# A two-layer decoder on one core: scan halves added by TensorE, keys and values of the second cross-attention made earlier, a new order of work

## The chip, the cores and the metric

The program runs on one core of a Trainium2 chip. The metric is the device time of one execution in microseconds (us). Four engines compute: TensorE (PE in the profile), VectorE (DVE), ScalarE (ACT) and GpSimd (POOL); SyncE (SP) issues most of the DMAs. Each engine works through its own list of instructions in the order in which they are written, and waits on semaphores for the others.

## The reference, cut to what matters

Four sequences of 512 tokens with 128 features go through two layers of three blocks each. Every block adds to the running `x` what it computes of its layer norm.

```python
x = x + _L0_attn_ref(_layernorm(x), ...)    # linear recurrence: y = C * scan(B x) + D x, complex states
x = x + _L0_xattn_ref(_layernorm(x), ctx_1024, ctx_1024, mask, ...)   # 16 heads over 32 context rows
x = x + _L0_ffn_ref(_layernorm(x), ...)     # 8 routed experts, top 2, and a shared expert
x = x + _L1_attn_ref(_layernorm(x), ...)    # differential attention, 8 heads, two maps each
x = x + _L1_xattn_ref(_layernorm(x), ctx_1024, ctx_1024, mask, ...)   # 16 heads over 32 context rows
x = x + _L1_ffn_ref(_layernorm(x), ...)     # ternary weights: relu(x W1) W2
...
    _, states = jax.lax.associative_scan(combine, (A, Bu), axis=1)
    y = jnp.einsum('btn,on->bto', states, Cmat).real + jnp.einsum('bti,oi->bto', x, D)
```

## The kernel before, in words

A sequence is called a stream, s = 0 to 3. Stream s owns two PSUM banks, `X[s]` and `Y[s]`, and SBUF tiles such as `x`, `xn` (the normed input), `xT` (its transpose), `big`, `big2`, `kv`. One tile holds the whole stream, 128 partitions by 512 columns. There is no loop over streams on the engines: the order in which the steps of the four streams and six blocks stand is written out by hand as one list of calls per engine, some 120 calls on POOL, 240 on ACT, 270 on DVE and 300 on PE. A call such as `moments(4, 2)` is block 4, stream 2. `STEPS` fixes for each engine the order of the steps inside one stream; from it come the semaphore counts that `done(name, s, k)` waits for. Between streams any order is allowed that waits for nothing behind itself.

Each block begins in the same way: DVE takes `moments` (L1054), POOL makes the reciprocal deviation in `rstd_of` (L363 to L368), ACT applies it in `normed` (L618, four instructions of 128 by 128), PE transposes in `turn_in` (L1637) and ACT copies the result out in `turn_out` (L624). It ends with DVE's `residual` (L1062).

- Block 0, the recurrence. PE makes two products in `states` (L1650, L1651); DVE multiplies them by the rotation tables in `rotate_in` (L1068, L1069), adds the two halves in `scan_input` (L1073), runs the scan (L1078), and DVE and POOL rotate back (L1083, L389). The tables come from a chain of small DVE instructions (`turns_of_angle`, `phases`, with `decay_column` behind them) and three ACT instructions (`rotation_tables`, L733 to L736). `lru_out` is a group of 12 PE products (L1643).
- Block 1 and block 4, cross-attention. `context` on PE (L1661, L1662) makes keys and values of the 32 context rows, `kv_out` on ACT (L633, L634) copies them out, `cross_blocks` on POOL spreads them. Then come scores (PE), a maximum (L1091 or L1113), a shift by it (DVE in block 1, L1096; POOL in block 4, L394), `weights_exp` (ACT), `sums` (DVE: two reductions L1119 and a reciprocal L1122), `weights_normed` (POOL, L402), four transposes and `cross_weigh`, `cross_out` (PE).
- Block 2, the experts. `routing` is a chain of 14 small DVE instructions (L1129 to L1145). Each of the five hidden chunks j is `gated` (L1731), `silu` (ACT), `upped` (L1739), `silu_times_up` (L1153), `spread_comb` (L1752) and `times_comb` (L1159); `down` is 20 products (L1643).
- Block 3, the attention. `values`, `keys_queries`, `squares`, `unit_vectors`, `unit_turn` and three bf16 parts (`part0`, `part1`, `part2`) prepare it; parts go through DRAM to be stacked. Then 64 units follow each other, 16 a stream: PE `differences` (L1790), ACT tanh (L704), PE `scores` (L1804), DVE `logits` (L1195, L1198), ACT exp over 2,048 columns (L713), PE `weigh` (L1821). After every four units the heads are copied out, turned and divided (`heads_out`, `heads_turn`, `heads_in`). A stream's heads are closed by `heads_over_sums` (L259 to L264), `head_mean_squares` and `heads_normed` (L268, L269): on POOL for streams 0 to 2, in `heads_end`, and on DVE for stream 3, in `heads_over_last` and `heads_normed_last`.
- Block 5: `ternary_up` (L1857) with relu on ACT, and `ternary_down` (16 products, L1643).

`keep_clocked(n, bank, ...)` on PE (L1626) issues n products of the identity with itself; nobody reads them. `preload` on ACT (L729) loads a table of functions.

Each engine's list decides what waits behind what: where an instruction waits, all that stands behind it on its engine waits too.

## Time and profile before

| | us |
|---|---|
| median of 3 runs | 464.7 |
| lowest and highest of them | 463.08, 468.36 |
| the profiled execution, its own time | 461.6 |
| its span, first to last instruction | 459.9 |

The profile is of one execution. Its span is 1.7 us shorter than that execution's time; what lies around it is taken as unchanged. Busy times over the span: PE 413.1, DVE 364.6, ACT 349.0, POOL 198.7 us. An instruction's row gives its start and how long it took; the next one on the same engine often starts some 0.1 us before that has ended, so the advance of an engine is read from start to start.

### The profile page before, as it was taken

The numbers are of one execution on the slowest core, as the hardware profiler recorded it, in microseconds if no ns is written. First come the engines' busy times: TensorE is split into PE (matmuls) and PEld (weight loads), VectorE is DVE, ScalarE is ACT, GpSimd is POOL, SyncE is SP. The second block draws the span as 40 slices with busy tenths as digits, with TensorE's granted clock in tenths as the row PEclk, the third lists the DMA queues.
The fourth block names the chain that finished last, engine by engine and source line by source line (L and its number), as shares of the span: only waits on it lengthen the run. The fifth ranks groups of instructions, "written<-read, shape, count | busy, mean of one in ns | idle before, by whom it ended". The sixth has DMA issues, their size and how long they took to land.

```text
span 459.9 us, 7017 instructions
## 1 busy us (share of the span) xinstructions
PE 413.1 (90%) x2536; PEld 211.1 (46%) x2536; DVE 364.6 (79%) x602; ACT 349.0 (76%) x467; POOL 198.7 (43%) x275
## 2 busy tenths in 40 slices
PE   4696998899999996899999999999999997889996
PEld 4375876554664884312222122122212246657556
DVE  4698889888554767879999999999989969987311
ACT  3834567985634578899999999999999955586851
POOL 5548788412021065390004731650053218888640
PEclk9898999999999999589999999999999997999999
DMA  9930000000000047630030003000000000000002
GB/s 212 266 41 1 1 1 1 1 1 0 1 0 1 11 162 276 224 123 30 1 108 32 0 1 119 20 0 2 1 1 0 1 0 1 0 3 1 23 1 68
DMA packets 18082, 20.01 MB, mean 44 GB/s; under 512 B 3328, under 2 KB 15616, under 8 KB 18048
## 3 DMA queue, kind: packets, MB, share of 16 engines
q1 hardware_dynamic: 17904, 19.24, 14.1%
q10 hardware_dynamic: 144, 0.33, 0.3%
q8 instruction: 20, 0.33, 0.3%
q14 instruction: 14, 0.11, 0.1%
HBM read 11.18 MB, written 7.34 MB: 40 GB/s over the span
## 4 chain that ended last, share of the span: by engine, by line
PE 36%; DVE 27%; ACT 20%; issue 11%; POOL 4%; DMA 1%; DVEq 0%; ACTq 0%
PE ps L1643 10%; DVE big L1198 9%; DVE big L1195 7%; ACT big L704 5%; ACT xn L618 4%; ACT big L713 4%; PE ps L1739 3%; PE ps L1731 3%; PE ps L1688 3%; PE ps L1821 2%; PE ps L1857 2%; PE ps L1637 2%; PE ps L1703 2%; POOL rstd L367 2%; PE ps L1804 2%
## 5 line engine op out<-in xcount | busy, mean ns | idle before, releaser
L713 ACT ACTIVATE big<-big 128x2048 f32<-128x2048 f32 x64 | 123.5, 1929 | 0.5 <-PE ps L1821 0.3
L1195 DVE TENSOR_TENSOR big<-ps,big 128x1024 f32<-128x1024 f32 x64 | 78.0, 1219 | 13.7 <-ACT big L704 10.3
L1198 DVE SCALAR_TENSOR_TENSOR big<-ps,big 128x1024 f32<-128x1024 f32 x64 | 77.8, 1215 | 0.0
L1804 PE MATMUL ps<-qstack,kstack 64*128 64x512 bf16 x256 | 69.3, 392 | 7.3 <-DVE big L1198 5.7
L704 ACT ACTIVATE big<-ps,rows 128x1024 f32<-128x1024 f32 x64 | 72.2, 1128 | 0.3 <-PE ps L1790 0.3
L1821 PE MATMUL ps<-big,vals 128*32 128x512 f32 x512 | 68.5, 609 | 0.0
L363 POOL TENSOR_SCALAR offset<-bst 128x4 f32<-128x4 f32 x24 | 6.2, 259 | 117.3 <-DVE bst L1054 116.3
L618 ACT ACTIVATE xn<-x,offset,rstd 128x128 f32<-128x128 f32 x96 | 39.4, 483 | 19.9 <-POOL offset L368 19.9
L1804 PEld LDWEIGHTS ps<-qstack,kstack 64*128 64x128 bf16 x256 | 13.5, 95 | 79.4 <-DVE big L1195 37.7
L1643 PE MATMUL ps<-wt,big 128*128 128x128 f32 x352 | 44.8, 281 | 2.2 <-DVE big L1083 2.0
L1643 PEld LDWEIGHTS ps<-wt,big 128*128 128x128 f32 x352 | 42.7, 196 | 5.2 <-issue 3.6
L1790 PE MATMUL ps<-qstack,kstack 128*128 128x512 bf16 x128 | 40.4, 398 | 3.9 <-issue 2.3
L402 POOL TENSOR_TENSOR big<-big,rs 128x512 f32<-128x512 f32 x32 | 33.9, 1076 | 17.0 <-DVE rs L1122 16.8
L1062 DVE TENSOR_TENSOR x<-ps,x 128x512 f32<-128x512 f32 x24 | 16.2, 678 | 30.0 <-PE ps L1643 30.0
L649 ACT ACTIVATE big<-ps 128x512 f32<-128x512 f32 x32 | 18.2, 595 | 12.6 <-PE ps L1703 12.5
L367 POOL TENSOR_TENSOR rstd<-veps,neg_half 128x4 f32<-128x4 f32 x24 | 25.2, 1049 | 2.0
L1626 PE MATMUL ps<-ident 128*128 128x128 f32 x134 | 22.9, 314 | 2.3 <-POOL ident L424 2.2
L645 ACT ACTIVATE big<-big 128x512 f32<-128x512 f32 x32 | 19.4, 623 | 7.2 <-POOL big L394 7.2
L1626 PEld LDWEIGHTS ps<-ident 128*128 128x128 f32 x134 | 20.6, 223 | 8.6 <-issue 6.1
L1637 PE MATMUL ps<-ident,xn 128*128 128x128 f32 x96 | 15.7, 287 | 9.6 <-ACT xn L618 8.9
L1119 DVE TENSOR_REDUCE rs<-big 128x16 f32<-128x512 f32 x32 | 20.6, 677 | 4.4 <-ACT big L645 4.4
L373 POOL TENSOR_TENSOR x<-x,rows 128x512 f32<-128x512 f32 x16 | 20.2, 1268 | 8.6 <-ACT xn L618 8.6
(225 smaller groups left out, 763.7 us busy)
## 6 DMA issues: line engine op xcount, KB each, us to landing
parts<-big SPq DMA_DIRECT2D x8, 384.0 KB, 3.7
qstack<-parts SPq DMA_DIRECT2D x16, 192.0 KB
kstack<-parts SPq DMA_DIRECT2D x16, 192.0 KB
parts<-big SPq DMA_DIRECT2D x8, 256.0 KB, 3.0
x<-x_in SPq DMA_DIRECT2D x4, 256.0 KB, 4.6
parts<-big SPq DMA_DIRECT2D x8, 128.0 KB, 3.5
out<-x SPq DMA_DIRECT2D x4, 256.0 KB, 2.3
wt<-w_in SPq DMA_DIRECT2D x1, 964.0 KB, 6.4
```

The lines of the kernel that those rows point to most:

```text
L367: link(pool.tensor_tensor(rstd[s][:, :], veps[s][:, :], neg_half[:, 0:NT], ALU.pow))
L402: pool.tensor_tensor(a, a, rs[s][:, g, :].unsqueeze(2).broadcast_to([P, HG * NT, CTX]), ALU.mult) \
L618: ins = act.activation(xn[s][:, t, :], x[s][:, t, :], ACT.Identity, scale=rstd[s][:, t:t + 1], bias=offset[s][:, t:t + 1])
L704: act.activation(gate_t[:, n % 2, :, :], pair, ACT.Tanh, scale=rows[:, a + h:a + h + 1]) \
L713: act.activation(prob[n % 4][:, :, :, :], logit[n % 2][:, :, :, :], ACT.Exp) \
L1195: dve.tensor_tensor(logit[n % 2][:, :, 0, :], quad[:, 0, :, :], gate_t[:, n % 2, :, :], ALU.add) \
L1198: dve.scalar_tensor_tensor(logit[n % 2][:, :, 1, :], quad[:, 1, :, :], -1.0, gate_t[:, n % 2, :, :], ALU.mult, ALU.subtract).then_inc(sig( ...
L1626: pe.matmul(bank[:, 0:P], ident[:, :], ident[:, :], start=True, stop=True)
L1643: ins = pe.matmul(dst[:, t * P:(t + 1) * P], lhs[:, t * P:(t + 1) * P], rhs, start=(a == 0), stop=(a == len(pairs) - 1))
L1790: ins = pe.matmul(pair[:, j, :], kstack[s % 2][:, h, (c + j) * P:(c + j + 1) * P], qstack[s % 2][:, h, :], start=True, stop=True)
L1804: ins = pe.matmul(quad[:, m, j, :], kstack[s % 2][r, h, (c + j) * P:(c + j + 1) * P], qstack[s % 2][r, h, :], start=True, stop=True)
L1821: ins = pe.matmul(acc[q:q + 32, :], vals[s][:, c + j, h + hh, :], prob[(2 * k + hh) % 4][:, j, m, :], start=(c + j == 0), stop=(c + j == K ...
```

## The change

It has five parts.

1. Scan halves. `scan_input` is gone from DVE. PE adds the halves by two products with the identity into `Y[s]` (`add_halves`), and the scan reads PSUM. The two chains of small DVE instructions, angle and decay, are merged into one (`angle_and_decay`), instruction beside instruction.
2. Keys and values of block 4. `context(1, s)` waits for the last `silu_times_up` of its stream, not for `rests`, and `kv_out(1, s)` stands inside the experts' stage on ACT. `differences(0)` and `scores(0)` no longer wait for `kv_out`; `turn_in(3, s)` does.
3. The norm of block 4 for streams 0 to 2 is made on POOL by `normed_late`, not on ACT. ACT keeps stream 3.
4. Stream 3's heads: six of eight are divided on POOL (`heads_over_first`), the last two on DVE.
5. All lists are rewritten. In block 1 the streams come in the order 0, 2, 1, 3 and all four are through DVE's shift and sums before the first `silu_times_up`; in block 2 all four streams interleave, where before streams 0 and 1 went ahead of 2 and 3. Ahead of the last `down`, `keep_clocked` issues 19 products, before 37; in the first seven attention units it issues 27, before none.

```diff
 STEPS = {
-    "pe": "xn_turned states_in kv_made delta_made xn_turned q_made".split()
+    "pe": "xn_turned states_in halves_added kv_made delta_made xn_turned q_made".split()
...
+                def normed_late(s):
+                    pool.wait_ge(*done("rstd_ready", s, 4))
+                    for t in range(NT):
+                        ins = pool.tensor_scalar(xn[s][:, t, :], x[s][:, t, :], rstd[s][:, t:t + 1],
+                                                 offset[s][:, t:t + 1], ALU.mult, ALU.add)
+                    ins.then_inc(sig(f"late_normed{s}"), 1)
...
+                def heads_over_first():
+                    pool.wait_ge(sig("first_sums"), 1)
+                    heads_over_sums(pool, link, 3, FIRST).then_inc(sig("first_squares"), 1)
...
-                def scan_input(s):
-                    dve.wait_ge(*done("recurrence", s, 0))
-                    dve.tensor_tensor(big[s][:, 0, :], big[s][:, 0, :], big[s][:, 1, :], ALU.add) \
-                        .then_inc(*made("recurrence", s))
-
                 def scan(s):
-                    dve.wait_ge(*done("recurrence", s, 1))
-                    dve.tensor_tensor_scan(big[s][:, 2, :], decay[:, 0:1].broadcast_to([P, T]), big[s][:, 0, :],
+                    dve.wait_ge(*done("halves_added", s, 0))
+                    dve.tensor_tensor_scan(big[s][:, 2, :], decay[:, 0:1].broadcast_to([P, T]), Y[s],
                                            0.0, ALU.mult, ALU.add).then_inc(*made("recurrence", s))
...
                 def heads_over_last():
                     dve.wait_ge(sig("head_sums"), 4)
-                    heads_over_sums(dve, link, 3).then_inc(sig("head_squares"), 1)
+                    heads_over_sums(dve, link, 3, LAST).then_inc(sig("head_squares"), 1)
...
+                def add_halves(s):
+                    pe.wait_ge(*done("recurrence", s, 0))
+                    pe.matmul(Y[s], ident[:, :], big[s][:, 0, :], start=True, stop=False)
+                    pe.matmul(Y[s], ident[:, :], big[s][:, 1, :], start=False, stop=True) \
+                        .then_inc(*made("halves_added", s))
...
                     else:
-                        pe.wait_ge(*done("rests", s, 0))
+                        pe.wait_ge(*done("silu_times_up", s, FCH - 1))
...
                     if n == 0:
                         pe.wait_ge(*done("rests", 2, 1))
-                        pe.wait_ge(*done("kv_out", 2, 1))
...
-                exps(34)
+                attention(3, 63)
```

The order is shown at three places. First DVE at the start of the recurrence; `big0` is stream 0's tile, `ps` PSUM. Before, each stream's halves are multiplied, added and scanned in turn:

```order
L1068 TENSOR_TENSOR big0<-ps,tab_c 128x512
L1069 TENSOR_TENSOR big0<-ps,tab_s 128x512
...
L1073 TENSOR_TENSOR big0<-big0 128x512
L1078 SCALAR_TENSOR_TENSOR big0<-decay,big0 128x512
L1068 TENSOR_TENSOR big2<-ps,tab_c 128x512
L1069 TENSOR_TENSOR big2<-ps,tab_s 128x512
L1083 TENSOR_TENSOR big20<-big0,tab_c 128x512
L1073 TENSOR_TENSOR big2<-big2 128x512
L1078 SCALAR_TENSOR_TENSOR big2<-decay,big2 128x512
```

Now three streams are multiplied first, and the scans read PSUM:

```order
L1083 TENSOR_TENSOR big0<-ps,tab_c 128x512
L1084 TENSOR_TENSOR big0<-ps,tab_s 128x512
L1083 TENSOR_TENSOR big1<-ps,tab_c 128x512
L1084 TENSOR_TENSOR big1<-ps,tab_s 128x512
L1083 TENSOR_TENSOR big2<-ps,tab_c 128x512
L1084 TENSOR_TENSOR big2<-ps,tab_s 128x512
L1088 SCALAR_TENSOR_TENSOR big0<-decay,ps 128x512
L1088 SCALAR_TENSOR_TENSOR big1<-decay,ps 128x512
L1093 TENSOR_TENSOR big20<-big0,tab_c 128x512
```

The addition (L1073) has gone, and one stream's scan stands behind the next streams' multiplications. Second, ACT ahead of the attention, from stream 3's lengths (`ss3`) to the first tanh (`big22<-ps,rows`), before:

```order
L684 ACTIVATE ss3<-ss3 128x128
L633 ACTIVATE kv0<-ps,cols 128x32
L634 ACTIVATE kv0<-ps 128x128
L633 ACTIVATE kv2<-ps,cols 128x32
L634 ACTIVATE kv2<-ps 128x128
L633 ACTIVATE kv1<-ps,cols 128x32
L634 ACTIVATE kv1<-ps 128x128
L729 ACT_TABLE_LOAD
L729 ACTIVATE scrap<-half_pi 128x1
L704 ACTIVATE big22<-ps,rows 128x1024
```

and now:

```order
L708 ACTIVATE ss3<-ss3 128x128
L753 ACT_TABLE_LOAD
L753 ACTIVATE scrap<-half_pi 128x1
L728 ACTIVATE big22<-ps,rows 128x1024
L713 ACTIVATE big3<-ps 128x512 x2
L728 ACTIVATE big22<-ps,rows 128x1024
```

The six copies of keys and values have moved forward, as has the pair for stream 3 that stood behind the third exp. Third, POOL at the end of the attention, from the norm of stream 2 (`rstd2`) to the first shifts of block 4 (`big20<-big0,mx0`), before:

```order
L363 TENSOR_SCALAR offset2<-bst2 128x4
L365 TENSOR_SCALAR veps2<-bst2 128x4
L367 TENSOR_TENSOR rstd2<-veps2,neg_half 128x4
L368 TENSOR_TENSOR offset2<-offset2,rstd2 128x4
L394 TENSOR_TENSOR big20<-big0,mx0 128x4x4x32 x3
L373 TENSOR_TENSOR x1<-x1,rows 128x512
L394 TENSOR_TENSOR big20<-big0,mx0 128x4x4x32
```

and now:

```order
L372 TENSOR_SCALAR offset2<-bst2 128x4
L374 TENSOR_SCALAR veps2<-bst2 128x4
L376 TENSOR_TENSOR rstd2<-veps2,neg_half 128x4
L377 TENSOR_TENSOR offset2<-offset2,rstd2 128x4
L389 TENSOR_SCALAR xn2<-x2,rstd2,offset2 128x128 x4
L269 TENSOR_TENSOR qT3<-big23,rzo3 128x4x96
L270 TENSOR_TENSOR cT3<-big23,rzo3 128x4x96
L271 TENSOR_TENSOR qT3<-qT3,cT3 128x4x96
L272 TENSOR_SCALAR cT3<-qT3 128x4x96
L273 TENSOR_TENSOR cT3<-cT3 128x4x96
L410 TENSOR_TENSOR big20<-big0,mx0 128x4x4x32 x4
```

Nine instructions have come ahead of the shifts, and the bias of stream 1 (`x1<-x1,rows`) now stands ahead of them all.

## Rows read from the trace of the kernel before

**Rows 1.** Busy time by stretch: us, then per engine busy (instructions), PE clock, DMA.
```profile
21.60:85.20 63.60, 56.03 (x469) 43.94 (x467) 56.74 (x116) 37.25 (x85) 45.16 (x65) 0.95 0.09 11
89.80:165.60 75.80, 74.92 (x398) 46.91 (x399) 51.28 (x109) 45.42 (x84) 17.41 (x27) 1.00 0.06 20
165.60:185.30 19.70, 13.15 (x91) 10.72 (x88) 15.14 (x24) 15.88 (x31) 9.87 (x13) 0.98 0.61 213
185.30:198.00 12.70, 11.81 (x42) 4.75 (x42) 10.10 (x10) 10.98 (x13) 4.87 (x7) 0.50 0.54 185
198.00:372.30 174.30, 165.68 (x950) 40.47 (x942) 163.05 (x189) 172.66 (x131) 55.41 (x55) 1.00 0.08 28
372.30:407.50 35.20, 29.30 (x232) 20.64 (x224) 31.73 (x57) 19.15 (x35) 25.00 (x28) 0.90 0.00 1
411.70:456.40 44.70, 43.16 (x278) 29.88 (x277) 17.00 (x32) 27.17 (x54) 24.49 (x31) 1.00 0.05 15
```

**Rows 2.** Timeline of ACT and DVE, the rotation tables: start, us, instruction, idle before.
```profile
16.40 1.28 ACT L729 ACT_TABLE_LOAD   x1
21.64 0.69 DVE L1068 TENSOR_TENSOR big<-ps,tab_c 128x512 f32<-128x512 f32 x1 [3.17 <-ACT tab_c L736]
```

**Rows 3.** Groups of DVE instructions, 21.6 to 85.3 us: busy, mean ns, idle before.
```profile
L1096 DVE TENSOR_TENSOR big<-ps,mx 128x512 f32<-128x512 f32 x13 | 8.3, 677 | 0.0
L1119 DVE TENSOR_REDUCE rs<-big 128x16 f32<-128x512 f32 x12 | 7.7, 674 | 0.9 <-ACT big L645 0.9
L1073 DVE TENSOR_TENSOR big<-big 128x512 f32<-128x512 f32 x4 | 2.7, 680 | 0.0
L1069 DVE TENSOR_TENSOR big<-ps,tab_s 128x512 f32<-128x512 f32 x4 | 2.7, 679 | 0.0
```

**Rows 4.** Timeline of PE: an identity pair, the two products of `states`, the next instruction.
```profile
25.83 0.39 PE L1626 MATMUL ps<-ident 128*128 128x128 f32 x2
...
27.43 1.10 PE L1650 MATMUL ps<-xT,wt 128*128 128x512 f32 x2 [0.33 <-ACT xT L624]
...
29.23 0.61 PE L1643 MATMUL ps<-wt,big 128*128 128x128 f32 x4
```

**Rows 5.** Timeline of DVE: a residual, moments, the first and last of `routing(0)`.
```profile
78.91 0.63 DVE L1062 TENSOR_TENSOR x<-ps,x 128x512 f32<-128x512 f32 x1
...
80.25 1.37 DVE L1129 TENSOR_SCALAR sgm<-sgm 128x32 f32<-128x32 f32 x1
...
85.05 0.19 DVE L1145 TENSOR_TENSOR cpart<-rank,cpart 128x32 bf16<-128x32 f32 x1
```

**Rows 6.** Timeline of PE: two products of the experts that follow each other.
```profile
98.71 1.02 PE L1731 MATMUL ps<-xT,wt 128*128 128x512 f32 x2
99.57 1.02 PE L1739 MATMUL ps<-xT,wt 128*128 128x512 f32 x2
```

**Rows 7.** Timeline of ACT at the first attention units.
```profile
186.50 0.60 ACT L689 ACTIVATE big<-ps 128x512 bf16<-128x512 f32 x1 [1.49 <-PE ps L1777]
197.71 0.29 ACT L633 ACTIVATE kv<-ps,cols 128x32 f32<-128x32 f32 x1
198.03 1.14 ACT L704 ACTIVATE big<-ps,rows 128x1024 f32<-128x1024 f32 x1
```

**Rows 8.** Groups of ACT instructions, 198 to 374.4 us.
```profile
L618 ACT ACTIVATE xn<-x,offset,rstd 128x128 f32<-128x128 f32 x8 | 3.3, 481 | 0.0
```

**Rows 9.** Timelines: DVE's closing of stream 3's heads; POOL's first shift of block 4.
```profile
390.52 0.68 DVE L259 TENSOR_TENSOR qT<-big,rzo 128x512 f32<-128x512 f32 x1
395.94 0.68 DVE L1113 TENSOR_REDUCE mx<-big 128x16 f32<-128x512 f32 x1
379.83 2.09 POOL L394 TENSOR_TENSOR big<-big,mx 128x512 f32<-128x512 f32 x2 [2.25 <-DVE mx L1113]
```

**Rows 10.** Groups of POOL instructions, 198 to 372 us.
```profile
L260 POOL TENSOR_TENSOR cT<-big,rzo 128x512 f32<-128x512 f32 x3 | 3.2, 1078 | 0.0
L476 POOL TENSOR_SCALAR cap<-cap 128x128 f32<-128x128 f32 x4 | 2.2, 541 | 0.3
```

More of the change, by code:

```diff
@@ L1260, in phases @@
-                def phases():
-                    turns, frac, lowf = small[:, 3:4], small[:, 4:5], small[:, 6:7]
+                    per_turn = float(1 / (2 * np.pi))
+                    angle, theta, turns, frac, lowf = (small[:, i:i + 1] for i in (1, 5, 3, 4, 6))
+                    whole = smalli[:, 0:1]
+                    src = small[:, 0:1]
+                    z, q, r = (expt[:, a, 0:1] for a in range(3))
+                    power = expi[:, 0:1]
+                    a = step(dve.tensor_scalar(whole, angle, per_turn, None, ALU.mult))
@@ new lines, in angle_and_decay @@
+                    e = step(dve.tensor_scalar(z, src, -float(np.log2(np.e)), 127.0, ALU.mult, ALU.min))
+                    behind(a)
+                    a = step(dve.tensor_copy(turns, whole))
+                    behind(e)
+                    e = step(dve.tensor_scalar(power, z, -126.0, None, ALU.max))
+                    dve.tensor_scalar(r, src, -1.0, None, ALU.mult)
+                    behind(a)
+                    a = step(dve.scalar_tensor_tensor(theta, turns, -c1, angle, ALU.mult, ALU.add))
@@ new lines, in angle_and_decay @@
+                    behind(e)
+                    e = step(dve.tensor_copy(z, power))
+                    behind(a)
+                    a = step(dve.scalar_tensor_tensor(theta, turns, -c2, theta, ALU.mult, ALU.add))
+                    behind(e)
+                    e = step(dve.scalar_tensor_tensor(r, z, -0.693359375, r, ALU.mult, ALU.add))
+                    behind(a)
+                    a = step(dve.tensor_scalar(whole, theta, SPLIT * per_turn, None, ALU.mult))
+                    behind(e)
@@ new lines, in angle_and_decay @@
+                    e = step(dve.scalar_tensor_tensor(r, z, 2.12194440e-4, r, ALU.mult, ALU.add))
+                    behind(a)
+                    a = step(dve.tensor_copy(frac, whole))
+                    behind(e)
+                    e = step(dve.tensor_scalar(q, r, 1.0 / 5040, None, ALU.mult))
+                    behind(a)
+                    a = step(dve.tensor_scalar(frac, frac, 1.0 / SPLIT, None, ALU.mult))
+                    dve.tensor_scalar(power, z, 127.0, float(1 << 23), ALU.add, ALU.mult)
@@ L1262, in phases @@
+                    behind(e)
+                    e = step(dve.scalar_tensor_tensor(q, q, 1.0 / 24, r, ALU.add, ALU.mult))
+                    dve.tensor_scalar(turns, theta, per_turn, None, ALU.mult)
+                    behind(a)
+                    a = step(dve.tensor_scalar(lowf, lowf, per_turn, None, ALU.mult))
                     count, phase = qT[1][:, :], cT[0][:, :]
                     dve.wait_ge(sig("pool_constants"), COUNTED)
-                    link(dve.tensor_scalar(phase, count, turns, ROUNDER, ALU.mult, ALU.add))
@@ L1265, in phases @@
[L1265 to L1267 removed]
+                    behind(a)
+                    a = step(dve.tensor_scalar(phase, count, turns, ROUNDER, ALU.mult, ALU.add))
+                    behind(e)
+                    e = step(dve.scalar_tensor_tensor(q, q, 1.0 / 6, r, ALU.add, ALU.mult))
@@ new lines, in angle_and_decay @@
+                    behind(a)
+                    a = step(dve.tensor_scalar(phase, phase, ROUNDER, None, ALU.subtract))
+                    behind(e)
+                    e = step(dve.scalar_tensor_tensor(q, q, 1.0 / 2, r, ALU.add, ALU.mult))
+                    behind(a)
+                    a = step(dve.scalar_tensor_tensor(phase, count, frac, phase, ALU.mult, ALU.subtract))
+                    behind(e)
+                    e = step(dve.scalar_tensor_tensor(q, q, 1.0, r, ALU.add, ALU.mult))
@@ L1825, in weigh @@
                         ins.then_inc(sig("pair_used"), 1)
[L1827 removed]
+                reader = [done("rests", 3, 1)]
                 def turned_free(next_reader):
@@ L2020, in _ @@
                 keys_queries(0, 1)
+                gated(3, 3)
+                down(2)
+                upped(3, 3)
+                spread_comb(3, 3)
+                unit_turn(0)
+                context(1, 2)
+                turn_in(3, 1)
                 gated(4, 3)
```

1010 lines of the change are left out of this document (507 added, 503 removed).

## The prediction

> **What bounds the kernel now.** I first read the busy time by stretch [rows 1], then, inside each stretch, the timeline of the engine that is nearly always busy there. The reader is to see a chain of stretches with different masters. From 21.6 to 85.2 us DVE is busy 56.74 of 63.6 us. From 89.8 to 165.6 PE is busy 74.92 of 75.8: these are the experts, and they end with stream 3's last `down` product. From 165.6 to 185.3 nobody is full: one chain runs through stream 3's residual, norm and unit vectors. From 185.3 to 198.0 the attention starts, with PE at a granted clock of 0.50. From 198.0 to 372.3 ACT is busy 172.66 of 174.3; PE with 165.68 and DVE with 163.05 stand close behind it. To 407.5 DVE leads again (31.73 of 35.2), and from 411.7 PE does (43.16 of 44.7).
>
> So an edit is worth what it does to the master of its stretch. I sum against the profiled execution (461.6 us, of which 1.7 lie outside the span). The median shown, 464.7, lies 3.1 above it, so I put the same difference on my sum at the end. A measurement of this kernel can tell about 1%, 4.65 us, from no change.
>
> **Term 1: up to the end of the last `down` product, -2.4 us.**
>
> The tables come earlier. DVE stands idle for 3.17 us before its first rotation at 21.64, while ACT loads a table of functions for 1.28 us [rows 2]. In the new list this load stands at the start, and the two chains of small instructions run interleaved. I take 1.2 off: the rotation starts at 20.4.
>
> DVE's work up to the end of `routing(0)` at 85.24 [rows 5] changes as follows. Four additions go; one takes 0.68 us [rows 3] and advances DVE by some 0.64, so -2.6. A small group on the heads' rows moves into idle time, -0.9. Added ahead of the first routing are two maxima and four shifts of 0.6 each (3.6), two reductions and a reciprocal for stream 3 twice (3.2), and one residual with its moments, 1.35, which is 78.91 to 80.25 [rows 5]. That is 8.2 more, because all four streams now go through the cross-attention before stream 0's expert work is let go. Waits: before has 63.6 - 56.74 = 6.9 us of DVE idle [rows 1], of which I leave 1.9 as latency within chains that stay. Laying the durations of before along the new list I find 6.7 us of waits in place of the other 5.0 (two scans behind PE's additions, stream 2's residual, the first scores, stream 1's maximum), so +1.7. In all 63.6 - 2.6 - 0.9 + 8.2 + 1.7 = 70.0, from 20.4: `routing(0)` ends at 90.4, 5.2 later than before.
>
> PE then has less left. Of its 75.8 us from 89.8 on, 8.9 are already done by then (cross scores, turns, `weigh` and `out` of the later streams 5.5, gate logits 0.85, two products of stream 2's experts 1.73, each 0.86 from start to start [rows 6], fillers 0.8). Two gated products of before (0.87) and three contexts (1.35) come back: 69.1 are left. They start 2.2 after `routing(0)`, and I add 1.5 of PE waiting behind the other three routings, which are 5.0 us each on DVE (80.25 to 85.24, [rows 5]). 90.4 + 2.2 + 69.1 + 1.5 = 163.2 instead of 165.6.
>
> The cost of adding the halves on PE isn't shown. The nearest row is the pair of `states`, 27.43 to 29.23, 1.8 us for the same shapes [rows 4], and twice that at half clock; the lowest is nothing, since the products run while DVE rotates the next streams, as the order shows. I take it as hidden but for the first two scans, which is in the waits above. The scan then reads PSUM instead of SBUF. The trace has both for a DVE pass of this size: 679 ns with a PSUM operand, 680 without [rows 3], so I price it at nothing; below, I have no reason for a gain.
>
> Here a rule speaks against the change. The Trainium skill, "Perfetto Trace Analysis", section "Optimizing Scalar/DVE Operations", gives DVE about 60 ns of access overhead on SBUF and about 125 ns on PSUM. By it four scans would cost 4 x 65 ns = 0.26 us more, an estimate from that page; the rows above show no such difference. By the one the term is -2.4, by the other -2.1.
>
> The bounds of this term: -8 if the waits are hidden altogether and no routing reaches PE, +5 if PE's additions run at half clock and each of the three later routings costs PE some 2 us more.
>
> **Term 2: the start of the attention, -0.7 us.** ACT no longer copies stream 3's keys and values ahead of the first tanh, 197.71 to 198.03, 0.32 us [rows 7]. PE ran at 0.50 from 185.3 to 198.0 [rows 1], and ACT waited 1.49 us for a turned part [rows 7]; products at full clock would save about 1. Against that stand eight fillers (an identity pair advances PE by 0.44 at full clock, which I read as 0.22 each, 1.8 in all) ahead of the scores of unit 2. The chain from the last `down` to the unit vectors keeps its order, so I leave its 19.7 us [rows 1]. Bounds: -2.5 if the clock comes back whole, +4 if the fillers are late and at half clock.
>
> **Term 3: ACT in the attention, -3.1 us.** Two streams' norms leave ACT: eight instructions, 3.3 us busy [rows 8], which advance it by 3.1. ACT is the master here, so the whole amount counts. On POOL the nearest row is a `tensor_scalar` of 128 by 128, 0.54 us [rows 10], so a stream costs 2.2; POOL is busy 55.41 of 174.3 [rows 1], which hides it. What is late next is PE, which has 8.6 us of room (174.3 - 165.68); the 27 fillers at the head use up at most 27 x 0.22 = 5.9 of it. Bounds: -3.3, and 0 if PE is the bound.
>
> **Term 4: the tail, -2.0 us.** DVE's closing of stream 3's heads takes from 390.52 to 395.94, 5.4 us [rows 9]. A quarter of the columns is some 1.5, so -3.9. Two maxima of 0.6 stand behind it now, -1.2. But POOL's first shift now stands behind stream 2's norm (2.2) and three quarters of the heads: passes of 1.08 to 1.27 us [rows 10], five of them, 5.8 whole, so some 4. Less the 2.25 that POOL waited [rows 9] and less the bias moved ahead (1.3), the first shift comes some 2.7 later. What is left for stream 3's chain, which sets the residuals, is about half of the DVE gain; behind 411.7 PE has the same work as before and is full. I take -2.0, with bounds of -6 and +2.5.
>
> **The sum.** -2.4 - 0.7 - 3.1 - 2.0 = -8.2: a profiled time of 453.4, and 456.5 on the basis of the median.
>
> **The rivals.**
>
> *The work packs better.* If the new waits of DVE in the front are hidden, term 1 is near -6; if stream 3's chain gets all of what DVE saves, term 4 is near -5: -6 - 0.7 - 3.1 - 5 = -14.8, 449.9. For it: POOL and ACT are far from full in both stretches [rows 1]. Against it: the cross-attention of all four streams is now ahead of the experts on the engine that was already full.
>
> *The gains are given back.* The 5.2 us by which the first routing ends later aren't made up, because PE in the experts' stage cannot start early on what isn't routed. Then term 1 is 0 and term 3 shrinks to about -1.5 because PE takes over as master of the attention: with the rest, -4.2 + 1 for late fillers is -3.2, 461.5, within 1%. For it: PE has only 5% of room in the attention [rows 1].
>
> *Slower: the routings stand in line.* The place is DVE at the start of the experts' stage. The later routings stand on it one behind the other, 5.0 us each, with `silu_times_up` behind them. If PE has nothing that is routed for three of them, it waits 15.0 us, of which my sum has 1.5: +13.5 turns -8.2 into +5.3, so 470.0. It decides from about 14.4 us of waiting on (8.2 + 4.65 + 1.5), where PE's share in the experts' stage falls to 69.1 / (69.1 + 14.4) = 83%; it was 99% [rows 1]. If the granted clock falls on top of it, as in the 12.7 us at 0.50 [rows 1], the waiting needed is less. For it: in before PE had two streams' experts to work on while the others were routed. Against it: gated and upped products need no routing, and five chunks of them are PE work of 1.7 us each [rows 6].
>
> *The attention starts late.* If the 27 fillers fall where ACT waits for PE, term 2 is +4 and not -0.7: -3.5, the same place as the second rival; I count it there.
>
> **How the numbers follow.** Forecast 0.50, better 0.14, given back 0.24, slower 0.12. The likeliest case's own range is -5 to -12, 452.7 to 459.7. The range that holds 8 in 10 reaches down into the better case, 447, and up through the given-back case to 466, since the slower one is left out but for its mildest part. Faster by over 1%: forecast and better, 0.64; within 1%: 0.24; slower: 0.12.
>
> **What would show it.** In the new profile the first rotated product should start near 20.4, `routing(0)` end near 90.4 and the last `down` near 163, with PE above 95% in between; adding the halves should appear on PE with DVE waiting under 1 us for each. The attention should show no norm on ACT for streams 0 to 2, about 171 us from the first tanh to the last logits, and an ACT still busier than PE. DVE should close the heads in some 1.5 us, and the first shift of block 4 come some 2.7 later, seen from the last exp. The prediction is wrong if PE's share in the experts' stage falls below 83%, if PE overtakes ACT in the attention, or if the waits of DVE before the first routing grow beyond 12 us.

## The result and the profile after

The changed kernel takes 470.3 us (median of 20 runs, 464.94 to 471.42) where before takes 464.3 (20 runs, 461.23 to 468.66): 1.3% slower, ratio 1.0132 with a 95% interval of 1.0108 to 1.0156. The profiled execution took 469.8 us with a span of 467.9, 8.0 more than the span of before. Its difference is larger than that of the medians because the profile of before was taken of one of its shorter executions; the shares below are in the 8.0 of the profiles. Each run of the experiments was taken beside runs of before on one chip, the chips of the experiments differ, and so the ratio to before is the safer number (0.01 of it is 4.6 us); where two runs are compared by their medians the text says so.

The stretches of the changed kernel, in the columns of [rows 1]: the front to the end of `routing(0)`, the experts, the chain to stream 3's unit vectors, the start of the attention, the attention to the last exp, block 4, the end.

```profile
21.60:96.50 74.90, 67.97 (x524) 50.85 (x522) 61.04 (x121) 43.52 (x99) 49.37 (x74) 0.95 0.08 10
101.70:170.10 68.40, 67.86 (x334) 41.26 (x332) 42.34 (x87) 38.58 (x74) 11.40 (x20) 1.00 0.08 27
170.10:192.90 22.80, 15.43 (x89) 12.86 (x88) 14.16 (x22) 15.09 (x28) 11.29 (x19) 0.85 0.57 199
192.90:204.50 11.60, 9.95 (x65) 5.65 (x66) 9.61 (x10) 10.63 (x11) 5.85 (x9) 1.00 0.42 144
204.50:379.80 175.30, 168.44 (x962) 42.88 (x961) 164.20 (x191) 172.56 (x125) 58.10 (x59) 1.00 0.08 27
379.80:413.50 33.70, 29.37 (x245) 23.84 (x245) 27.52 (x55) 16.31 (x30) 26.48 (x33) 0.90 0.00 1
417.50:464.50 47.00, 43.15 (x284) 30.23 (x282) 17.55 (x34) 27.70 (x54) 25.98 (x32) 1.00 0.07 18
```

The reader is to see three things. PE is again full through the experts (67.86 of 68.40), but they start 12 us later. The chain behind the last `down` product, 19.7 us before [rows 1], takes 22.8 with the clock at 0.85. And at the end PE is busy 43.15 of 47.00, where it was 43.16 of 44.7 before: there PE is no longer full.

Step by step, from the timelines of both profiles (differences of start and end times of the same calls):

| stretch | forecast | measured |
|---|---|---|
| to the end of the last `down` (165.62, now 170.12) | -2.4 | +4.5 |
| from there to stream 3's unit vectors (185.30, now 192.85) | 0 | +3.0 |
| from there to the end of the second exp (195.03, now 201.79) | -0.7 | -0.8 |
| from there to stream 2's attention residual (372.21, now 376.33) | -3.1 | -2.6 |
| from there to the end of the last `down` of block 5 (456.41, now 464.45) | -2.0 | +3.9 |
| sum | -8.2 | +8.0 |

So the sizes of the two terms of the attention held, and the loss sits in the front, in the chain behind it, and in the tail. In the front DVE waits longest for residuals (L1077, PE's output products) and for cross scores (L1101):

```profile
DVE x L1077 <- PE ps L1703: 6.1, 4, 3.5
DVE mx L1101 <- PE ps L1757: 5.3, 6, 1.3
```

(us in total, times, longest.) These waits are of two kinds. The longest one, and three others from 57 us on:

```profile
36.77 0.69 DVE L1077 TENSOR_TENSOR x<-ps,x 128x512 f32<-128x512 f32 x1 [3.48 <-PE ps L1703]
...
57.49 1.29 DVE L1101 TENSOR_REDUCE mx<-ps 128x16 f32<-128x512 f32 x2 [1.19 <-PE ps L1757]
...
62.31 0.69 DVE L1077 TENSOR_TENSOR x<-ps,x 128x512 f32<-128x512 f32 x1 [0.76 <-PE ps L1703]
64.22 1.29 DVE L1101 TENSOR_REDUCE mx<-ps 128x16 f32<-128x512 f32 x2 [1.21 <-PE ps L1757]
```

Ahead of the first PE works at full clock and without a gap, from 32.95 to 39.69 us, most of it on output products: there it simply has more ahead of the residual than DVE has. The other three, 3.2 us in all, stand behind products that PE does at half clock. Its timeline, stream 2's first scores and stream 3's output products of the recurrence:

```profile
52.73 1.12 PE L1740 MATMUL ps<-xT,wt 128*128 128x512 f32 x2 [0.46 <-ACT xT L648]
54.63 0.80 PE L1754 MATMUL ps<-key_blocks,qT 32*128 32x128 f32 x4 [0.78 <-ACT qT L664]
55.23 0.32 PE L1757 MATMUL ps<-masked_key,vals 32*128 32x128 bf16 x2
...
57.39 1.22 PE L1703 MATMUL ps<-wt,big 128*128 128x128 f32 x4
...
61.39 0.66 PE L1703 MATMUL ps<-wt,big 128*128 128x128 f32 x4
```

Products of the same form, in groups of four rows, take 1.22 us at 57.39 and 0.66 at 61.39. The clock by stretch, there and in the chain of stream 3:

```profile
55.00:61.00 6.00, 6.00 (x41) 5.52 (x40) 4.78 (x9) 0.63 (x1) 4.50 (x6) 0.50 0.00 0
...
178.00:184.00 6.00, 5.44 (x22) 5.12 (x23) 2.97 (x6) 2.85 (x7) 3.05 (x5) 0.50 0.62 224
```

In both PE ran at 0.50, 1.2 of 2.4 GHz. In before the same calls ran at full clock. It has falls of its own, from 20.7 to 24.1, 37.8 to 41.2, 184.5 to 198.2 and 385.9 to 392.7 us: the first lies where DVE still waits for the tables, the second ends in a wait of DVE of 1.6 us, the third lies at the attention's start, the fourth beside a full DVE. The changed kernel has the last of these too. Its mean granted clock is even the higher one (0.978, before 0.970), so what counts is where a fall lies.

### The profile page after: what moved, and what is told of

The parts are those of the page before. It is cut to its first block, busy times and chain, and to the rows that moved or that the text cites. A ratio compares the mean times of both kernels' runs of the same rounds, so it can differ in the third digit from the quotient of the medians.

```text
span 467.9 us, 7125 instructions
## 1 busy us (share of the span) xinstructions
PE 421.6 (90%) x2588; PEld 219.1 (47%) x2588; DVE 356.0 (76%) x600; ACT 341.3 (73%) x450; POOL 205.3 (44%) x292
## 4 chain that ended last, share of the span: by engine, by line
PE 54%; DVE 21%; ACT 14%; issue 6%; POOL 3%; DMA 1%; DVEq 0%; POOLq 0%; ACTq 0%
PE ps L1703 11%; DVE big L1208 8%; DVE big L1205 7%; PE ps L1885 5%; PE ps L1868 5%; PE ps L1754 4%; PE ps L1684 3%; PE ps L1797 3%; PE ps L1805 3%; ACT xn L642 3%; PE ps L1921 3%; PE ps L1697 3%; ACT big L728 2%; PE ps L1855 2%; PE ps L1769 2%
## 5 line engine op out<-in xcount | busy, mean ns | idle before, releaser
L1868 PE MATMUL ps<-qstack,kstack 64*128 64x512 bf16 x256 | 66.6, 381 | 6.6 <-DVE big L1208 6.2
L728 ACT ACTIVATE big<-ps,rows 128x1024 f32<-128x1024 f32 x64 | 71.2, 1113 | 0.0
L642 ACT ACTIVATE xn<-x,offset,rstd 128x128 f32<-128x128 f32 x84 | 34.4, 484 | 20.0 <-POOL offset L377 20.0
L1077 DVE TENSOR_TENSOR x<-ps,x 128x512 f32<-128x512 f32 x24 | 16.2, 680 | 30.4 <-PE ps L1703 23.4
L1855 PE MATMUL ps<-qstack,kstack 128*128 128x512 bf16 x128 | 38.6, 383 | 0.2 <-ACT big L728 0.2
L269 POOL TENSOR_TENSOR qT<-big,rzo 128x512 f32<-128x512 f32 (+1 forms) x4 | 4.1, 1026 | 75.8 <-DVE rzo L1233 75.8
L1684 PE MATMUL ps<-ident 128*128 128x128 f32 x170 | 26.3, 303 | 5.4 <-POOL ident L444 2.2
L1684 PEld LDWEIGHTS ps<-ident 128*128 128x128 f32 x170 | 24.0, 215 | 10.8 <-issue 8.5
L1754 PE MATMUL ps<-key_blocks,qT 32*128 32x128 f32 x256 | 23.7, 311 | 2.9 <-ACT qT L664 1.9
```

The costliest lines, as they stand in the source:

```text
L642: ins = act.activation(xn[s][:, t, :], x[s][:, t, :], ACT.Identity, scale=rstd[s][:, t:t + 1], bias=offset[s][:, t:t + 1])
L728: act.activation(gate_t[:, n % 2, :, :], pair, ACT.Tanh, scale=rows[:, a + h:a + h + 1]) \
L1684: pe.matmul(bank[:, 0:P], ident[:, :], ident[:, :], start=True, stop=True)
L1754: ins = pe.matmul(dst, qT[s][r, c], key_blocks[s][r, :, :], start=True, stop=(l == 1), skip_group_check=True)
L1855: ins = pe.matmul(pair[:, j, :], kstack[s % 2][:, h, (c + j) * P:(c + j + 1) * P], qstack[s % 2][:, h, :], start=True, stop=True)
L1868: ins = pe.matmul(quad[:, m, j, :], kstack[s % 2][r, h, (c + j) * P:(c + j + 1) * P], qstack[s % 2][r, h, :], start=True, stop=True)
```

## Experiments

My first theory: the parts are worth what was forecast, and the new order of the front loses. Its rival: the parts themselves cost, the halves on PE above all. Four runs take the change apart: one part alone, or one half of the program from each kernel.

**The halves of part 1 alone**, in the order of before and without the merged chains:

```diff
                 rotate_in(0)
+                rotate_in(2)
                 head_rows()
-                scan_input(0)
                 scan(0)
-                rotate_in(2)
+                rotate_in(1)
...
                 states(1)
-                keep_clocked(4, X[3])
+                add_halves(0)
+                add_halves(2)
                 turn_in(0, 3)
                 context(0, 0)
                 states(3)
+                add_halves(1)
                 lru_out(0)
```

> The kernel before with the first part alone: PE adds the scan halves into Y[s], the scan reads PSUM, and DVE multiplies one more stream ahead of each scan; all else stands as before. Theory (the parts are worth what was forecast, the new order loses): the first cross maximum starts 1.5 to 2.5 us earlier than at 47.03, and the time falls by 1 to 2.5 us. Rival (eight products more fill PE where it is short): the time rises by 2 to 5 us and PE's waits in the first 60 us shrink to nothing.

466.6 us, ratio 1.0072 (1.0035 to 1.0110): slower by some 3 us, the rival's side. The first cross maximum starts at 47.95, 0.9 us later and not 1.5 to 2.5 earlier. DVE waits for PE at the first residual:

```profile
34.77 0.69 DVE L1062 TENSOR_TENSOR x<-ps,x 128x512 f32<-128x512 f32 x1 [4.17 <-PE ps L1634]
```

This residual started at 32.87 before. Between PE's `states(1)` and `lru_out(0)` now stand three pairs of identity products, 1.72 us each from start to start; that DVE has 0.64 us less to do for each stream gains nothing here. The granted clock is 1.00 in this profile from 21.6 to 85.2 us, so this wait comes of PE's added work and not of a fall of its clock.

**Part 3 alone**, the norm of block 4 on POOL, all three streams (the same for streams 1 and 2):

```diff
                 rstd_of(4, 0)
+                normed_late(0)
...
-                normed(4, 0)
```

> The kernel before with the third part alone: POOL makes block 4's norm for streams 0 to 2, each right behind its reciprocal deviation. Theory: ACT is the master of the attention, the last exp ends 3 us earlier than at 374.30, and the time falls by 2 to 3.5 us. Rival (PE or DVE is the master as soon as ACT gives way): the last exp ends within 1 us of before and the time changes by less than 1 us.

462.1 us, ratio 0.9974 (0.9940 to 1.0008): about 1 us faster and not clear of none; the interval reaches from 2.8 us faster to 0.4 slower. Nearer the rival: the whole 3.3 us taken off ACT did not come back as time.

**The changed front with the rest of before, and the other way round.** All engines' lists are cut ahead of `differences(0)` and its tanh; part 2 goes with the front, parts 3 and 4 with the rest.

> The changed kernel up to the unit vectors of stream 3 (parts one and two and the new order there), the kernel before from the first attention unit on (its order, ACT's norm, DVE's closing of the heads, no fillers in the units). Theory (the front's new order loses): 6 to 8 us slower than before, about as slow as the whole change. Rival (the loss sits in the tail's order): within 2.5 us of before.

467.3 us, ratio 1.0104 (1.0053 to 1.0155): 4 to 5 us slower, less than the 6 to 8 expected, nearer the theory.

> The kernel before up to the unit vectors of stream 3, the changed kernel from the first attention unit on (parts three and four, the new order of the tail, the fillers). Theory: the attention gives 1 to 2 us, the tail takes 2 to 3 back, so within 1.5 us of before. Rival (the loss sits in the tail's order): 4 us slower or more. The sum of this run's and the front run's differences should come to the whole change's 6 to 8 us if the two halves do not act on each other.

463.4 us, ratio 0.9990 (0.9957 to 1.0024): no difference. Its profile shows the forecast gain and its loss side by side: from the second exp to stream 2's residual 174.6 us where before needs 177.2 (-2.5), from there to the end of the last `down` 87.6 where before needs 84.2 (+3.4). The two halves' differences add up to 0.9% where the whole has 1.3%; their intervals are too wide to tell whether the halves act on each other.

So there are two places: the front, and the tail that gives the attention's gain back. For the front I formed a second theory from the timelines: the two falls of the clock.

**Identity products in PE's idle places of the front:**

```diff
-                keep_clocked(1, X[0], done("xT_ready", 0, 1))
+                keep_clocked(3, X[0], done("xT_ready", 0, 1))
...
                 cross_scores(0, 1, 0, 1)
+                keep_clocked(2, X[0], done("shifted", 0, 2))
                 cross_q(0, 2)
+                keep_clocked(3, X[0], done("shifted", 0, 2))
```

> The changed kernel with seven identity products more on PE in the idle places of 42 to 55 us (two ahead of the first scores, two behind stream 1's scores, three behind stream 2's queries). Theory (the clock's fall at 54.8 us, on top of the output products of stream 3's recurrence, costs the front 3 us): the granted clock between 54 and 62 us is 1.00, those products take 2.9 us instead of 4.9, the last down product ends 3 us earlier than at 170.1, and the time falls by 2 to 3.5 us against the changed kernel. Rival (DVE's chain decides, PE only waits for it): the end of the last down product moves by less than 1 us.

467.6 us, ratio 1.0107 (1.0081 to 1.0132). The timeline of PE has the products where it stood idle, and what follows them at full clock:

```profile
54.20 0.83 PE L1684 MATMUL ps<-ident 128*128 128x128 f32 x6
55.14 0.49 PE L1754 MATMUL ps<-key_blocks,qT 32*128 32x128 f32 x4
...
56.61 0.71 PE L1703 MATMUL ps<-wt,big 128*128 128x128 f32 x4
```

From the first rotation to the last `down` it is 145.3 us (22.10 to 167.41) instead of 148.5: 3.2 less, as expected. The three waits of DVE from 57 us on shrink from 3.2 to 0.2 us in all, while the wait of 3.48 stays. So in the profile the clock's part of the front is shown. In the time it is less sure: by the medians the run is 2.7 us faster than the changed kernel, by the ratios 1.2, and the intervals of the two ratios overlap.

**Identity products ahead of stream 3's turn:**

```diff
+                keep_clocked(14, X[0], done("rests", 0, 1))
                 turn_in(3, 3)
```

> The changed kernel with 14 identity products more on PE where it stands idle for 3.2 us ahead of the turn of stream 3's normed input. Theory (the clock's fall at 177.8 us is what makes the chain from the last down product to stream 3's unit vectors 22.7 us long and not 19.7): the granted clock there is 1.00, the chain takes 20 to 20.5 us, and the time falls by 2 to 3 us against the changed kernel. Rival (ACT's order decides, which puts two more instructions ahead of stream 3's norm): the chain stays within 0.7 us of 22.7.

467.9 us, ratio 1.0126 (1.0092 to 1.0160): 2.5 us faster than the changed kernel by the medians, but only 0.3 by the ratios, so in the time no gain is shown. Four of the six runs lie between 467.5 and 467.9, the other two at 469.7 and 471.0. PE's timeline of the chain, in the changed kernel and in this one:

```profile
178.56 1.08 PE L1697 MATMUL ps<-ident,xn 128*128 128x128 f32 x4 [3.16 <-ACT xn L642]
179.44 1.48 PE L1684 MATMUL ps<-ident 128*128 128x128 f32 x6
180.72 1.91 PE L1703 MATMUL ps<-wt,xT 128*128 128x128 f32 x8
182.42 1.91 PE L1835 MATMUL ps<-wt,xT 128*128 128x256 f32 x4
```

```profile
175.05 3.29 PE L1684 MATMUL ps<-ident 128*128 128x128 f32 x28
178.39 0.63 PE L1697 MATMUL ps<-ident,xn 128*128 128x128 f32 x4
178.86 0.83 PE L1684 MATMUL ps<-ident 128*128 128x128 f32 x6
179.80 1.13 PE L1703 MATMUL ps<-wt,xT 128*128 128x128 f32 x8
180.76 1.03 PE L1835 MATMUL ps<-wt,xT 128*128 128x256 f32 x4
```

The turn starts 8.4 us behind the last `down` in both; most steps behind it take little more than half as long. The chain takes 20.4 us instead of 22.7. But PE falls to 0.50 again right behind it, from 191.0 to 194.4 us, where the changed kernel ran at 1.00, and from stream 3's unit vectors to the end of the second exp it takes 9.9 us instead of 8.9.

**The tail without the 16 and the 6 identity products of block 4:**

> The changed kernel without the 16 and the 6 identity products that stand ahead of stream 0's first turn and behind stream 1's second scores in block 4. Theory (they run at half clock from 391.9 to 396.0 and hold up turns and scores whose input is there at 392.9): stream 1's second scores end about 3 us earlier after the last exp, DVE's wait of 2.65 us for them goes, and the time falls by 1.5 to 3 us against the changed kernel. Rival (without them the clock stays at half for longer, or POOL decides): the time changes by less than 1 us or rises.

473.0 us, ratio 1.0233 (1.0174 to 1.0292): slower than the changed kernel, a miss. In that kernel PE was at half clock among these products only until 392.6 us, not to 396.0. What I took for a hold-up goes with a clock that stays up behind it; without it PE is at half from 408 to 420:

```profile
408.00:420.00 12.00, 11.17 (x63) 9.77 (x62) 8.37 (x17) 5.72 (x13) 8.43 (x14) 0.50 0.01 2
```

**The changed kernel with the halves back on DVE:**

> The changed kernel with the first part undone: DVE adds the halves itself ahead of each scan, PE has no products for it, and the order of all else is the changed one. Theory (eight products of 0.86 us on PE in a front that waits for PE cost more than four additions of 0.64 us on DVE): the last down product ends 1 to 3 us earlier and the time falls by 1 to 3 us against the changed kernel. Rival (in the changed order the products are hidden behind the multiplications of the next streams): the time rises by 1 to 2.5 us.

477.0 us, ratio 1.0301 (1.0269 to 1.0334): much slower, on the rival's side, and for a reason that neither side had:

```profile
27.00:34.00 7.00, 3.66 (x17) 3.69 (x18) 6.93 (x10) 0.49 (x2) 5.76 (x5) 0.52 0.08 11
48.00:67.00 19.00, 17.15 (x97) 12.43 (x98) 13.06 (x21) 7.87 (x19) 10.64 (x13) 0.50 0.01 1
```

By the medians it is 6.7 us slower than the changed kernel. DVE's own four additions are 2.6 of that. The rest goes with the clock: with the products gone PE is busy 3.66 of 7 us at the scans, 26 us of the front run at half clock, and DVE waits 8.8 us in all for cross scores where the changed kernel waits 5.3. That the products pay for themselves by keeping PE busy fits these numbers, but no run put other work in their place, so it is argued. In the order of before they cost 3 us: the worth of part 1 is not a number of its own.

**Three moves in the tail:**

```diff
+                cross_scores(1, 3, 2, 3)
                 ternary_down(0)
                 cross_turn(1, 2, 1)
                 turn_in(5, 1)
-                cross_scores(1, 3, 2, 3)
...
+                sums(1, 3, 1)
                 residual(4, 2)
                 moments(5, 2)
-                sums(1, 3, 1)
...
-                rstd_of(5, 2)
                 weights_normed(1, 3, 2)
                 weights_normed(1, 3, 3)
+                rstd_of(5, 2)
```

> The changed kernel with three calls moved in the tail: on PE stream 3's second scores of block 4 stand ahead of stream 0's down products, on DVE its second sums stand ahead of stream 2's residual, on POOL its last two normed weights stand ahead of stream 2's reciprocal deviation. Theory (the end of the changed kernel is the late chain of stream 3, whose residual of block 4 comes 69.6 us after the last exp and not 62.8): that residual comes 3 to 5 us earlier, and the time falls by 1.5 to 3 us against the changed kernel. Rival (PE is full to the end, so the order of its work is worth nothing): the time changes by less than 1 us.

479.2 us, ratio 1.0329 (1.0283 to 1.0376): a miss, and the expected gain turned into a new wait.

```profile
438.61 0.69 DVE L1129 TENSOR_REDUCE rs<-big 128x16 f32<-128x512 f32 x1 [6.84 <-ACT big L669]
```

Stream 3's first sums now wait 6.8 us for an exp. On ACT it stands behind the copies of two turns, stream 1's input of block 5 and stream 2's second weights, and on PE both turns stand behind the `down` products; ACT waits 8.2 us there. PE, DVE and POOL were given a new order and ACT kept its old one. With both sets of products added, the same moves gave 474.3:

> The changed kernel with the seven products in the front, the 14 ahead of stream 3's turn, and the three moves in the tail, all at once. Theory (three separate losses that add up, 2.7 + 2.4 + 1.5 to 3): the time falls by 6 to 8 us against the changed kernel, to 462 to 465, no slower than the kernel before. Rival (what one mends, the next wait takes back): it falls by less than 4 us, and the kernel stays slower than before.

Ratio 1.0221 (1.0183 to 1.0259), the rival's side: the three moves cost more than the products gain. Without them, below, it is 466.6.

**The attention alone changed**, front and tail of before (of its lists two edits are shown; the heads' turns stand as in the changed kernel):

```diff
                 rstd_of(4, 0)
+                normed_late(0)
...
                 keys_queries(3, 1)
                 context(1, 1)
                 context(1, 2)
+                keep_clocked(8, X[2], done("rests", 2, 1))
                 attention(0, 1)
```

> The kernel before with the changed attention alone, from its first unit to the last exp (the norm of streams 0 and 1 on POOL, the fillers in the first units, the changed places of the heads' turns); front and tail are those of before, and so are the halves on DVE and the closing of the heads on DVE. Theory (the attention is what the change gains, 0.8 us at its start and 2.5 behind it, and the old tail keeps it): 2.5 to 3.5 us faster than before. Rival (the tail starts from the same clock and takes it back, as in the run that changed all from the attention on): within 1 us of before.

462.6 us, ratio 0.9943 (0.9907 to 0.9979): 2.6 us faster than before by the ratio, the theory's value, and faster than both kernels. The attention runs from 194.3 to 369.0:

```profile
194.30:369.00 174.70, 167.77 (x962) 42.01 (x962) 164.73 (x191) 172.77 (x125) 62.81 (x68) 1.00 0.08 30
```

Before, the same calls run from 195.0 to 372.2. The norm on POOL alone gave about 1 us, in the interval above. What is left would lie in the new order of the lists, the heads' turns above all, and in the fillers of the first units; these were not taken apart.

**Part 4 alone** (six of stream 3's heads on POOL):

```diff
                 moments(4, 2)
+                heads_begun_first()
...
-                heads_begun(3)
+                heads_begun_last()
...
                 rstd_of(4, 2)
+                heads_over_first()
                 shift(0, 0)
```

> The kernel before with the fourth part alone: POOL divides six of stream 3's heads ahead of block 4's first shift, DVE the last two. Theory: DVE's closing falls from 5.4 us to 3.5 to 4, not to 1.5, POOL's first shift comes 2.5 to 4 us later, and the time changes by -1 to +1.5 us. Rival (the forecast's step: a quarter of the columns takes a quarter of the time, and stream 3's chain gains half of it): the time falls by 1.5 us or more.

464.0 us, ratio 1.0018 (0.9997 to 1.0039): nothing gained, against the forecast's step. Seen from the last exp, POOL's first shift comes 1.9 us later than before, and DVE closes the heads in 3.6 us, not 5.4. Part 2, the early keys and values, and the merged chains of part 1 were not tried alone.

It stood open whether the two mended falls add up, and whether the tail holds the rest.

**Both sets of products, the tail as changed** (the two diffs above together):

> The changed kernel with both sets of identity products, seven in the front and 14 ahead of stream 3's turn, and the tail as the change has it. Theory (two falls of the granted clock, each on its own part of the chain): the gains of the two single runs add up, 2.7 + 2.5 = 5.2 us, so 465 us, 0.2 to 0.7% slower than before. Rival (the second fall moves elsewhere once the first is gone): 467 us or more.

466.6 us, ratio 1.0069 (1.0038 to 1.0100): 3.7 us faster than the changed kernel by the medians, 2.9 by the ratios, whose intervals do not overlap; 4.9 in the profiles. With both, the gain is clear of the noise, and the time lies between the theory's 465 and the rival's 467. The rival has a part in it: in this profile too PE falls to 0.50 right behind the chain, from 188.0 to 191.4 us, and the attention's start takes 1.0 us longer than in the changed kernel.

**The same with the tail of before**, all lists from the last units of the attention on; stream 2's norm goes back to ACT and all of stream 3's heads to DVE, so that this takes back part 4 and a third of part 3 together with the order:

```diff
-                normed_late(2)
-                heads_over_first()
...
+                normed(4, 2)
```

> The same with both sets, and from the last units of the attention on the order of the kernel before, with stream 2's norm on ACT and stream 3's heads closed on DVE. Theory (the changed tail loses 2.5 to 3 us against the one of before, whatever stands ahead of it): 462 to 463 us, 2 to 3 us faster than with the changed tail and no slower than the kernel before. Rival (the tail only shows what the front hands it): within 1 us of the run with the changed tail.

463.3 us, ratio 1.0022 (0.9994 to 1.0050): no slower than before. PE from 416 us to the end of the last `down`, with the changed tail and with the old one behind the same front:

```profile
416.00:459.60 43.60, 40.09 (x268) 28.19 (x266) 15.59 (x30) 24.57 (x47) 23.35 (x29) 1.00 0.07 19
```

```profile
416.00:456.80 40.80, 39.38 (x262) 27.91 (x262) 15.01 (x29) 23.19 (x45) 20.61 (x27) 1.00 0.06 17
```

The work is nearly the same (40.09 and 39.38), the idle time is 3.5 and 1.4 us. With the changed tail, stream 3's cross residual starts 72.5 us behind stream 2's attention residual, with the old one 65.8: what PE has left to do behind it is then a chain through norm, turn and relu, with nothing of another stream beside it. The changed kernel's last products, and below them those of before:

```profile
454.54 0.66 PE L1697 MATMUL ps<-ident,xn 128*128 128x128 f32 x4 [1.02 <-ACT xn L642]
455.89 3.95 PE L1921 MATMUL ps<-xT,wt 128*128 128x512 f32 x8 [0.69 <-ACT xT L648]
460.62 3.84 PE L1703 MATMUL ps<-wt,big 128*128 128x128 f32 x32 [0.78 <-ACT big L742]
```

```profile
442.32 0.65 PE L1637 MATMUL ps<-ident,xn 128*128 128x128 f32 x4 [0.54 <-ACT xn L618]
442.81 6.27 PE L1857 MATMUL ps<-xT,wt 128*128 128x512 f32 x14
449.00 7.41 PE L1643 MATMUL ps<-wt,big 128*128 128x128 f32 x64
```

Before, the `down` products of two streams stand together at the end, and PE waits once, 0.54 us. Now one stream is alone there, and PE waits three times, 2.5 us in all.

So the 6 us of the medians are found: some 3 to 4 in two falls of the clock, some 2 to 3 in the tail as changed. This is not a gain over before. In the last run's profile the second exp still ends 2.0 us later than before (197.07, 195.03), and only the attention's 2.6 us make up for it.

## Why the prediction was wrong

*Term 1, the front: wrong by 6.9 us.* The step that failed is "laying the durations of before along the new list": they hold at the clock that PE had before, and in the new list PE's idle places have moved. The fall near 54.7 us cost 3.2 (shown by the seven products, in the profiles). The tables did not come 1.2 earlier. The load of the function table went, but it was not what DVE waited for: before, it ended at 17.68 us, and DVE's wait began at 18.47. The tables stand on ACT behind a norm that waits for POOL until 16.79,

```profile
16.79 1.65 ACT L642 ACTIVATE xn<-x,offset,rstd 128x128 f32<-128x128 f32 x4 [1.53 <-POOL offset L377]
```

and the first rotation starts at 21.60 as before. The waits of DVE were forecast at 6.7 + 1.9 us; it is idle 74.90 - 61.04 = 13.9, beyond the 12 that the prediction named as a sign of being wrong. So `routing(0)` ends 6.1 us later than forecast: 1.2 by the tables, 5.3 by waits, 3.2 of them by the clock, less 0.4 of work. What held: from 2.2 us behind `routing(0)`, a figure that no row of the prediction shows, 69.1 + 1.5 us were forecast to the last `down`, and 71.4 came, with PE at 99% from 101.7 on. The later routings were hidden; they took 3.7 to 3.8 us each, not 5.0, which holds for the first alone. The scan from PSUM takes 1.22 us as from SBUF, so the 0.26 us that stood against it do not show. The rival with the four routings, the one that ended on the slower side, thus did not happen, and that its 470.0 us meet the measured 470.3 is chance; its clause on the clock was the part that did happen, in another place.

*The chain to the unit vectors: wrong by 3.0.* "Keeps its order, so I leave its 19.7 us": it does keep its order, but not its clock. With the clock back it is 20.4. Of the 0.7 left, 0.6 lie ahead of stream 3's norm on ACT, which starts 6.7 us behind the last `down` and not 6.1; the two copies of keys and values that part 2 put ahead of it take 0.33 of that, from start to start.

*Term 2: right in size* (-0.8 for -0.7), *in part by chance*. The clock was 1.00 where it had been 0.50, which the prediction had put at up to -2.5. To the start of the first exp it gives 1.2 us (2.7 instead of 3.9); between the first two exps 0.4 are lost, where ACT waits for a part from DVE. Stream 3's copies, 0.32 in the forecast, lie behind this stretch.

*Term 3: right in size* (-2.6 for -3.1), *wrong in its working*. "ACT is the master here, so the whole amount counts" is not borne out: with this norm alone on POOL the time fell by about 1 us, at most 2.8 by the interval. That the stretch is 2.6 us shorter is shown; which of its edits does it is open.

*Term 4: wrong by 5.9.* POOL's first shift came 1.9 us later, seen from the last exp (forecast 2.7). "A quarter of the columns is some 1.5" measured 3.6 (400.11 to 403.71), where the whole took 5.4 [rows 9]:

```profile
400.11 0.76 DVE L269 TENSOR_TENSOR qT<-big,rzo 128x128 f32<-128x128 f32 x1
400.80 1.35 DVE L270 TENSOR_TENSOR cT<-big,rzo 128x128 f32<-128x128 f32 x1
402.19 1.02 DVE L271 TENSOR_TENSOR qT<-qT,cT 128x128 f32<-128x128 f32 x1
403.24 0.23 DVE L272 TENSOR_SCALAR cT<-qT 128x128 f32<-128x128 f32 x1
403.50 0.29 DVE L273 TENSOR_TENSOR cT<-cT 128x128 f32<-128x128 f32 x1
```

And "behind 411.7 PE has the same work as before and is full" is the step of this term that cost most: nearly the same work (43.15 us busy, before 43.16), but the last stream late, so that PE waits for it and needs 47.0 us where it needed 44.7. The run with the old tail shows that the loss goes with the tail as changed. What makes stream 3 late, a call of the new order, the norm of stream 2 or the heads on POOL, is not shown: part 4 alone cost nothing clear of noise, and the three moves meant to tell it ran into another wait.

## What to carry to other kernels

A step that "keeps its durations" keeps them only if the engine's clock does: when an order is changed, look where PE's idle places fall, whether the products behind them are waited for, and, once a fall is mended, where the next one lies. A call moved on one engine is held by the lists of the others: here three moves that left ACT's list alone cost some 9 us, while the attention, taken over whole with all its lists, kept its gain. And at the end of a program count what stands beside the last stream, not how much work is left.

## What the runs showed of the hardware

The clock fell from 2.4 to 1.2 GHz near 54.7 us although PE had stood idle for only 0.46 and 0.78 us between the products ahead (52.3 to 54.6 us); with identity products in those places it did not fall. The length of the idle places alone does not tell when it falls: before, PE stood idle 0.69 and 0.98 us between the same calls for the first stream (42.7 to 45.5 us), and the clock stayed at 1.00. It is not the same in each execution: over the 20 runs of the changed kernel the mean granted clock goes from 0.978 to 0.993 and the time from 471 to 464.9 with it. The Trainium skill, "TensorE: Matmul & The Clock Gate", "Part 1: The HAM clock gate", says that the throttled state is the default and activity releases it, and that the slow start varies from run to run. These runs agree in so far as added products kept the clock up and the granted clock varies between executions of one kernel.

A DVE pass of a quarter of the columns was not a quarter as long while POOL worked. POOL's instructions beside the rows above:

```profile
400.69 1.31 POOL L382 TENSOR_TENSOR x<-x,rows 128x512 f32<-128x512 f32 x1
401.97 1.09 POOL L410 TENSOR_TENSOR big<-big,mx 128x512 f32<-128x512 f32 x1
```

The two DVE passes that overlap them took 1.35 and 1.02 us; the two behind POOL's end at 403.06 took 0.23 and 0.29, where a pass over all columns takes 0.68 [rows 9]. The Trainium skill, "SBUF — State Buffer", section "Who interferes with whom", says that the two engines share a pair of ports that one of them holds at a time; the rows agree with that, and no run here tried DVE's closing without POOL's work.
